# Layer normalisation of the spline rows split between ScalarE and VectorE, and the decay table moved on GpSimd

**Profile.** How to read it: one execution, slowest core, us unless ns; L and a number is a source line. 1 busy time by engine, 2 the same in 40 slices (tenths; PEclk the granted TensorE clock), 3 DMA queues, 4 the chain that set the end, 5 groups by cost and what they waited for, 6 DMA issues and landing times.

```text
span 195.5 us, 5814 instructions
## 1 busy us (share of the span) xinstructions
PE 166.2 (85%) x2416; PEld 131.8 (67%) x2416; DVE 148.9 (76%) x440; ACT 103.4 (53%) x220; POOL 44.0 (23%) x58
## 2 busy tenths in 40 slices
PE   0158898969999999999589895999999999999740
PEld 0135737933988644899378594886697999999630
DVE  2699689989979999999998889982547436775274
ACT  2143673165614886652758996860894887230010
POOL 1548350000000040213681000000171000446150
PEclk9999999999999999999999998799969999999997
DMA  5923993000033000070496000000021000001347
GB/s 120 282 49 96 267 304 96 0 0 0 5 109 105 0 0 5 1 213 0 142 315 192 3 3 0 3 3 3 3 52 27 3 3 3 10 22 29 96 140 214
DMA packets 20634, 14.27 MB, mean 73 GB/s; under 512 B 2752, under 2 KB 18144, under 8 KB 20608
## 3 DMA queue, kind: packets, MB, share of 16 engines
q1 hardware_dynamic: 19680, 13.19, 23.1%
q0 software_dynamic: 416, 0.66, 1.3%
q10 hardware_dynamic: 512, 0.05, 0.2%
HBM read 8.33 MB, written 3.47 MB: 60 GB/s over the span
## 4 chain that ended last, share of the span: by engine, by line
PE 40%; DVE 36%; ACT 10%; DMA 6%; issue 4%; POOL 1%; SPq 1%; DVEq 0%; ACTq 0%; POOLq 0%
PE bank L893 7%; PE bank L915 4%; DVE stats L1116 4%; PE bank L981 4%; PE bank L775 4%; PE bank L973 4%; PE bank L759 3%; DVE xn L1125 3%; DMA picked_room<-rows_g 3%; PE bank L913 2%; DMA x<-in_L_attn_x 2%; PE bank L933 2%; DVE s L1310 2%; ACT hT_room L629 2%; DVE y L1264 2%
## 5 line engine op out<-in xcount | busy, mean ns | idle before, releaser
L759 PE MATMUL bank<-pT,xnT 128*128 128x512 f32 x64 | 30.3, 619 | 1.9 <-ACT ebuf L503 1.2
L775 PEld LDWEIGHTS bank<-w,ebuf 128*128 128x128 f32 x256 | 29.1, 191 | 1.9 <-issue 1.9
L775 PE MATMUL bank<-w,ebuf 128*128 128x129 f32 x256 | 29.4, 275 | 0.8 <-issue 0.8
L503 ACT ACTIVATE ebuf<-bank 128x512 f32<-128x512 f32 x32 | 18.5, 596 | 9.2 <-PE bank L759 9.2
L759 PEld LDWEIGHTS bank<-pT,xnT 128*128 128x128 f32 x64 | 11.3, 193 | 16.8 <-issue 9.8
L402 POOL TENSOR_SCALAR veps<-mv 128x4 f32<-128x4 f32 (+1 forms) x10 | 3.1, 312 | 67.8 <-DVE mv L1119 58.9
L716 PE MATMUL bank<-cst,xn 128*128 128x128 f32 x36 | 7.1, 331 | 12.4 <-DVE xn L1125 10.6
L716 PEld LDWEIGHTS bank<-cst,xn 128*128 128x128 f32 x36 | 4.8, 166 | 15.4 <-issue 10.0
L539 ACT ACTIVATE s<-bank 128x129 f32<-128x129 f32 x16 | 4.4, 276 | 18.4 <-PE bank L775 18.4
L453 POOL DMA_INDIRECT s<-rows_xn,idx_load x5 | 5.0, 999 | 38.9 <-DVE idx_load L1437 37.7
L403 POOL TENSOR_TENSOR rstd<-veps,neghalf 128x4 f32<-128x4 f32 (+1 forms) x10 | 11.6, 1164 | 0.8
(11 more groups left out here) (239 smaller groups left out, 402.7 us busy)
## 6 DMA issues: line engine op xcount, KB each, us to landing
w<-in_L_ffn_w SPq DMA_DIRECT2D x1, 2048.0 KB, 9.3
x<-in_L_attn_x SPq DMA_DIRECT2D x4, 256.0 KB, 4.9
rows_g<-zeros SPq DMA_DIRECT2D x1, 1024.0 KB, 12.4
hT_room<-zeros SPq DMA_DIRECT2D x1, 1024.0 KB, 5.5
xn<-zeros SPq DMA_DIRECT2D x1, 1024.0 KB, 5.5
rows_xn<-xn SPq DMA_DIRECT2D x4, 256.0 KB, 5.3
picked_room<-rows_g SPq DMA_DIRECT2D x4, 256.0 KB, 4.5
cst<-in_consts SPq DMA_DIRECT2D x1, 772.5 KB, 6.8
```

The costliest lines, as they stand in the source:

```text
L503: act.activation(ebuf[:, half % 2, j, :], psum(f"S{b}.{h}.{j}")[:, :], ACT.Exp).then_inc(bank_emptied[turn[f"S{b}.{h}.{j}"][0]], 1)
L759: done(pe.matmul(ob[:, :], xnT[:, keys], pT[:, queries], start=True, stop=True), f"S{b}.{h}.{j}")
L775: ins = pe.matmul(ob[:, 0:D + 1], ebuf[:, half % 2, j, P * i:P * i + P], xns[:, TB * b + j, :], start=(j == 0), stop=(j == TB - 1))
```

**Timings so far.**

| | before |
|---|---|
| time, median of 3 runs (lowest to highest) | 198.09 us (197.47 to 198.28) |
| the profiled execution's own time | 197.35 us |
| its span | 195.5 us |
| PE busy | 166.2 us (85%) |
| DVE busy | 148.9 us (76%) |
| ACT busy | 103.4 us (53%) |
| POOL busy | 44.0 us (23%) |
| chain that ended last, by engine | PE 40%, DVE 36%, ACT 10%, DMA 6%, issue 4% |

**Reference program.**

```python
xn = _layernorm(x)
s = _L0_attn_ref(xn)                      # softmax(-kl) @ xn
# in _L0_ffn_ref, on the rows xf of xn:
ffn_out = mag * directions[tile_idx] * output_scale[0]
y = xf + ffn_out
mu = y.mean(axis=-1, keepdims=True)
var = ((y - mu) ** 2).mean(axis=-1, keepdims=True)
y = (y - mu) / jnp.sqrt(var + EPS_LN) * norm_gamma + norm_beta
...
g = _silu(_L0_ffn_ref(xn, ...))
x = x + s * g
xn = _layernorm(x)                        # layer 1 begins here: retention attention,
                                          # and a mixture of 8 experts as its gate
```

**Modification.**

- VectorE no longer subtracts the mean and multiplies by 1/sqrt for the spline rows. After the statistics of a batch it writes the negated means (`nymean`), GpSimd multiplies them by 1/sqrt, and ScalarE applies scale and bias to each tile (`ffn_row`), 16 tiles in all.
- On ScalarE the tiles 0 to 7 stand between the exponentials of both score halves of batch 1, from the sixth exponential of the first half to the fifth of the second; the tiles 8 to 15 stand behind the copies of A9, A10 and A11.
- Gamma and beta are applied by VectorE in one wide multiply and one wide add for each batch of 8 tiles, in place of 16 operations of one tile each that did the whole normalisation.
- On VectorE `ffn_stats(1)` now comes ahead of `ffn_affine(0)`, and `ffn_affine(1)` comes behind `residual(0)`.
- On GpSimd `dtab` is filled behind quarter 3 rather than behind quarter 1 of the second normalisation.

```diff
--- before.py
+++ after.py
@@ -96,6 +96,7 @@
         veps = sb("veps", [P, NT])
         rstd = sb("rstd", [P, NT])
         nmean = sb("nmean", [P, NT])
+        nymean = sb("nymean", [P, NT])
         sumexp = sb("sumexp", [P, NT])
         rsum = sb("rsum", [P, NT])
         negent = sb("negent", [P, NT])
@@ -228,6 +229,8 @@
         hpre_ready = sem("hpre_ready")
         cal_exp = sem("cal_exp")
         onehot_ready = sem("onehot_ready")
+        nymean_ready = sem("nymean_ready")
+        yrows_ready = sem("yrows_ready")
         yaff_ready = sem("yaff_ready")
         silu_ready = sem("silu_ready")
         x2_ready = sem("x2_ready")
@@ -435,12 +438,13 @@
             for b in range(NB):
                 ts = slice(TB * b, TB * b + TB)
                 inv_sqrt(rstd[:, ts], mv[:, ts, 1], TB)
+                pool.tensor_tensor(nymean[:, ts], nymean[:, ts], rstd[:, ts], ALU.mult).then_inc(nymean_ready, 1)
             for q in range(NQ):
                 ts = slice(QT * q, QT * q + QT)
                 inv_sqrt(rstd[:, ts], mv[:, ts, 1], QT)
                 if q < 2:
                     pool.tensor_tensor(nmean[:, ts], nmean[:, ts], rstd[:, ts], ALU.mult).then_inc(nmr_ready, 1)
-                if q == 1:
+                if q == NQ - 1:
                     pool.wait_ge(consts_in, 16)
                     pool.wait_ge(x2_ready, 2)
                     link(pool.memset(dtab, 0.0))
@@ -568,8 +572,22 @@
             act.activation(nexp[:, :], negent[:, :], ACT.Exp, scale=-1.0).then_inc(nexp_ready, 1)
             act.wait_ge(consts_in, 16)
             act.activation(iota16[:, :], K("iota"), ACT.Copy).then_inc(iota_ready, 1)
-            attention_exps(1, 0)
-            attention_exps(1, 1)
+            def ffn_row(t):
+                if t % TB == 0:
+                    act.wait_ge(nymean_ready, t // TB + 1)
+                ins = act.activation(y[:, t, :], y[:, t, :], ACT.Identity, bias=nymean[:, t:t + 1], scale=rstd[:, t:t + 1])
+                if t % TB == TB - 1:
+                    ins.then_inc(yrows_ready, 1)
+
+            for j in range(TB):
+                attention_exp(1, 0, j)
+                if j >= TB - 3:
+                    ffn_row(j - (TB - 3))
+            for j in range(TB - 3):
+                attention_exp(1, 1, j)
+                ffn_row(j + 3)
+            for j in range(TB - 3, TB):
+                attention_exp(1, 1, j)
 
             def normalize2(q):
 
@@ -651,7 +669,10 @@
 
             attention_copy(2, range(1))
             ffn_silu(0)
-            attention_copy(2, range(1, QT))
+            for i in range(1, QT):
+                attention_copy(2, range(i, i + 1))
+                for t in range(3 * i - 3, min(3 * i, TB)):
+                    ffn_row(TB + t)
             ffn_silu(1)
             attention_copy(3, range(3))
             normalize2(0)
@@ -1264,21 +1285,20 @@
                     ins = dve.scalar_tensor_tensor(out=y[:, t, :], in0=picked[:, t, TDIR:TABW], scalar=row16[:, 1, t:t + 1],
                                                    in1=xn[:, t, 0:D], op0=ALU.mult, op1=ALU.add)
                 link(ins)
-                return tile_stats(y, tr)
-
-            def ffn_affine(b, n):
-
-                tr = range(TB * b, TB * b + TB)
-                dve.wait_ge(var_ready, n)
                 for t in tr:
-                    ins = dve.scalar_tensor_tensor(out=y[:, t, :], in0=y[:, t, :], scalar=mv[:, t, 0:1], in1=gamma[:, :],
-                                                   op0=ALU.subtract, op1=ALU.mult)
+                    ins = dve.bn_stats(stats[:, t, :], y[:, t, :])
                 link(ins)
-                dve.wait_ge(rstd_ready, n)
                 for t in tr:
-                    ins = dve.scalar_tensor_tensor(out=y[:, t, :], in0=y[:, t, :], scalar=rstd[:, t:t + 1], in1=beta[:, :],
-                                                   op0=ALU.mult, op1=ALU.add)
-                ins.then_inc(yaff_ready, 1)
+                    ins = dve.bn_aggr(mv[:, t, :], stats[:, t, :])
+                link(ins)
+                variances(dve.tensor_scalar(nymean[:, TB * b:TB * b + TB], mv[:, TB * b:TB * b + TB, 0], -1.0, None, ALU.mult))
+
+            def ffn_affine(b):
+
+                ts = slice(TB * b, TB * b + TB)
+                dve.wait_ge(yrows_ready, b + 1)
+                link(dve.tensor_tensor(y[:, ts, :], y[:, ts, :], bc(gamma[:, :].unsqueeze(1), [P, TB, D]), ALU.mult))
+                dve.tensor_tensor(y[:, ts, :], y[:, ts, :], bc(beta[:, :].unsqueeze(1), [P, TB, D]), ALU.add).then_inc(yaff_ready, 1)
 
             def key_bank(b, j):
                 n = min(3, TB - 3 * j)
@@ -1337,15 +1357,15 @@
                                   bc(K("decay_q").unsqueeze(1), [P, CQ, C]), ALU.mult).then_inc(bank_emptied[turn[f"QT{q}"][0]], 1)
 
             spline(0)
-            affine = [ffn_stats(0)]
+            ffn_stats(0)
             spline(1)
-            ffn_affine(0, affine[0])
-            affine.append(ffn_stats(1))
-            ffn_affine(1, affine[1])
+            ffn_stats(1)
+            ffn_affine(0)
             dve.wait_ge(negent_ready, 1)
             dve.wait_ge(nexp_ready, 1)
             link(dve.tensor_tensor(nexp[:, :], nexp[:, :], sumexp[:, :], ALU.mult))
             residual(0)
+            ffn_affine(1)
             residual(1)
             nth = [residual(q) for q in (2, 3)]
             normalize2(2, nth[0])
```

**Estimate beforehand.** VectorE was taken to bound the kernel from 64 to 104 us; 4.4 us of new idle time minus 3.8 us of saved work gave plus 0.6 us, so 198.7 us, 8 times in 10 between 196.9 and 200.3.

**After the run.** New time over old: 1.0082, so slower.

| | before | after |
|---|---|---|
| time, median of 20 runs each (lowest to highest) | 198.19 us (195.84 to 200.89) | 199.24 us (197.46 to 200.84) |
| ratio after to before, 95% interval | | 1.0082 (1.005 to 1.0114) |
| the profiled execution's own time, its span | 197.35 us, 195.5 us | 197.59 us, 195.7 us |
| DVE busy | 148.9 us | 145.9 us |
| ACT busy | 103.4 us | 108.2 us |

The account below looks back on a forecast made before the run.

Parts of the forecast that it names:

- the 0.6 us of the forecast: Net change on VectorE between 64 and 104 us: 4.4 us of new idle time minus 3.8 us of work saved.
- the class that had been given 0.37: The whole kernel slower by over 0.5%, chance 0.37; within 0.5% had 0.45, faster by over 0.5% had 0.18.
- VectorE's saving and its new waits: VectorE, 64 to 104 us: 8.8 us of short operations become about 5.0 us; three waits idle 2.5, 1.3 and 0.6 us.
- the way in which the forecast might have turned out faster: ScalarE gets through tiles 0 to 7 at TensorE's pace; VectorE keeps about 2 us of the saving, time 196.7 us.
- The second path through ScalarE and TensorE: SiLU of batch 1, near 91.8 us, delays A12's copy and A14; layer 1's first transposes 1 to 2 us late, partly absorbed.
- The table: the step that failed: Decay table on GpSimd: it ended in time before, so moving it gives nothing.
- All of it passes through: Behind 105 us, the shift from the changed stretch reaches the kernel's end whole.

**Why the prediction was right on the whole, and which step missed.**

The forecast was 198.7 us in a range of 196.9 to 200.3 us, with the likeliest outcome within 0.5% of before. Measured were 199.24 us and a ratio of 1.0082 (1.005 to 1.0114): the time is in the range and moved the way the 0.6 us of the forecast pointed, but by the ratio over twice as far, into the class that had been given 0.37 rather than the 0.45 of no change. In part this was luck: of the terms that made up the 0.6 us only 0.2 us was found, and most of the loss came through a term that the forecast had put at nothing.

The main cause of the loss is that the decay table's move put 3.9 us of GpSimd work beside VectorE's last normalisation of layer 1, which went from 1.11 to 2.35 us; with the table put back alone, the stretch from the first spline operation to the copied transposes fell from 43.39 to 42.56 us, against 41.90 us before. That is 0.83 of the 1.49 us lost. Another 0.46 us went when ScalarE's copy of the attention tile A12 was put ahead of its SiLU of batch 1 as well, which ended TensorE's stall ahead of the tile A14, and 0.20 us is left on VectorE's own chain. The shares depend on the order, as two paths end close together: with the copy moved first, it was worth 0.02 us and the table 1.27 us. Moved alone in the kernel before, the table cost 1.29 us.

- **VectorE's saving and its new waits.** The forecast took 3.8 us of work away and put 4.4 us of idle time back. Measured: the four old groups of eight were 8.77 us, the four wide operations 4.90 us, with the small means about 5.2 us in all, so 3.5 us saved; the waits were 1.99, 1.33 and 0.30 us, 3.6 us. The sum of +0.6 us was +0.2 us: in the chains, VectorE began the normalisation of quarter 3 at 39.70 us from its first spline operation rather than 39.51 us. The mechanism was right. Which wait mattered was less so: with all sixteen rows taken off ScalarE and the wait for them gone, the stretch was only 0.51 us shorter, as VectorE then waited 3.31 us for the SiLU. That SiLU is pinned by TensorE's tile A8, ScalarE's copy of it and a 1.28 us table load, and little of a saving on VectorE ahead of it could pass. So the way in which the forecast might have turned out faster, rows at TensorE's pace and 2 us of the saving kept, wasn't open: the rows did go at TensorE's pace, and the saving was not kept.
- **The second path through ScalarE and TensorE.** The forecast had the SiLU of batch 1 near 91.8 us ahead of the copy of A12, and the first transposes 1 to 2 us late, partly absorbed. Measured: it ended at 92.0 us, TensorE stood still for 1.33 us, and its first transposes began 31.99 rather than 30.24 us after the first spline operation, 1.75 us late. With the table put back, this path ended last, 0.66 us later than before, so the rest had been absorbed; with the copy also put ahead of the SiLU, 0.20 us remained. The step held.
- **The table: the step that failed.** "The table on GpSimd ended in time before, so moving it gives nothing." The forecast asked only whether the table's old place had held anything up. It didn't ask what the table would run beside in its new place. There it ran beside VectorE's last normalisation, and in the kernel before the move alone lengthened the stretch from 41.90 to 43.19 us.
- **All of it passes through.** The forecast said so of what comes behind 105 us. This isn't shown. The ratio, worth 1.0 to 2.3 us, agrees with the 1.49 us of the stretch, but the means of all runs differ by 0.62 us only, and no single trace can settle it: from the end of the stretch to the end of the span took between 87.7 and 90.4 us over the kernels profiled, which is more than any effect here.

The Trainium skill, "SBUF — State Buffer", section "Who interferes with whom", says that VectorE and GpSimd share a second pair of SBUF ports, which VectorE takes for a `tensor_scalar` in a two-port mode. By that rule normalisations written as `tensor_scalar` can collide with GpSimd, and statistics don't. The traces agree on both: the table stretched four `tensor_scalar` from 1.11 to 2.35 us, and in its old place it ran from 95.86 to 99.8 us beside statistics of VectorE that kept their 0.87 us. The same section says that a VectorE instruction with two inputs in SBUF contends with a GpSimd instruction that reads SBUF. VectorE's side doesn't show that: four gatings with two such inputs, from 98.49 us, ran inside GpSimd's addition (96.92 to 99.78 us) and kept their 1.14 us. The page also says that the other side is blocked for the whole instruction. Beside the table's clear (103.92 to 104.87 us) the trace fits that, as VectorE's second normalisation began at 104.16 and its third at 104.94 us. Beside the table's addition it isn't borne out as far as GpSimd's recorded ends can be trusted: the last normalisation ended at 106.25 us, GpSimd's addition at 107.92 us.

What stays open: that the two engines hold each other up is shown, but whether the pair of ports is the mechanism wasn't tried with another form of the normalisation. And the timed ratios of the repairs (0.9995 with the table back, 1.0007 with both) are too wide, by about 0.5% to each side, to rank the causes. That ranking rests on the traces.

**What to carry to other kernels.**

Ask of each moved operation not only whether its old place cost anything, but what starts at the same moment in the new one: an operation queued right behind a result on GpSimd can start together with what VectorE does with that result (here 0.02 us apart). Before paying ScalarE or VectorE work for an earlier start, follow the next thing in the in-order list of the engine that must answer; the SiLU behind a copy that waited for TensorE moved by 0.1 us when its input came 2.1 us earlier. And when two paths end within a microsecond of each other, test the repairs together as well as alone: here one of them was worth 0.02 us alone and 0.46 us with the other.

**What the hardware showed that was not expected.**

- Four 128x128 float32 normalisations on VectorE take 1.11 us, 1.63 us beside a GpSimd clear of 128x1024, and 2.35 us beside that clear and an addition of the same size. The delay falls on single operations: one of the four was recorded with 1.05 us, from 105.19 us, where the median of the eight in both groups was 0.34 us.
- It works the other way too: GpSimd's product of 128x8 took 0.20 us beside VectorE's small operations at 73.41 us and 1.12 us at 80.42 us, where it lasted until VectorE's first wide multiply (80.24 to 81.46 us) had ended. A 1.04 us power of GpSimd took 2.01 us at 88.55 us, beside VectorE's next wide multiply and addition. Neither was waited for.
- A normalisation between exponentials cost ScalarE little: from 74 to 80 us a pair of one row and one 128x512 exponential came every 0.86 us, which was TensorE's pace for one score bank in the kernel before.
